# Order and waits of the last layer and of the wide layers' seams, and gate products among the last attention steps

## The edit

It has these parts; all matmuls of the kernel before are still there.

- Last layer: the half hf = 0 keeps its order; in hf = 1 each token block runs all 32 f before the next one starts. The last block of all (n = 15) does its two 512-column halves one after the other, and its row block is evicted, added, normalised and stored in halves.
- From the last layer to the second pair of wide layers: group 32's products wait for the banks they write, one by one; its weight sums and forms are made after row blocks 5, 6 and 7; ScalarE's part of row block 7 comes after group 32's P7 copy. The gscr reloads wait for the last w3 block, and the weights of group 32 are loaded behind w3.
- Between two wide layers: P1 waits for C11 only, P2 for C21; C12 comes back in three DMAs with a semaphore each; the order of the forms is another, and T2 and T4 each wait for fewer earlier forms. Some blocks have other places (OPS, OUTS, W3BLK).
- From the gate to the first wide layer: group 0's P1 waits for two banks only, the rest later.
- From attention to the gate layer: the last steps of TensorE, VectorE and ScalarE are written out, with the products of gate unit 0 (its P1 and P7 first, by w) between them; slots 14 and 15 of x1 are transposed to PSUM of their own, and the query row of slot 15 is loaded to another place ahead of time. The sums for pair 0 are made one step earlier, the forms of unit 0 after the loop.

The core of the diff:

```diff
 # last layer, TensorE
-        e.wait_ge(s["HACT"], HA(32 * rb + 31, 6))
+        e.wait_ge(s["HACT"], HA(32 * rb + 31, 5))
...
             if hf == 0:
+                for f in range(24):
+                    if f % 4 == 0:
+                        e.wait_ge(s[f"W3{f // 4}"], 16 * (rb + 1))
+                    for tb in range(4):
+                        if f == 0 and tb == 2:
+                            e.wait_ge(s["HACT"], HA(32 * rb + 31, 6))
+                        one(f, tb, 0)
+                        mm = one(f, tb, 1)
+                    mm.then_inc(s["W3MM"], 1)
...
+            for k in range(3):
+                e.wait_ge(s[f"B12R{k}"], 16 * (2 * rb + 2))
             for tb in range(4):
+                e.wait_ge(s["W3EV"], 8 * rb + tb + 1)
+                if rb == 1 and tb == 3:
+                    for oh in range(2):
+                        for f in range(32):
+                            mm = one(f, tb, oh)
+                        mm.then_inc(s["W3MM"], 1)
+                    continue
+                for f in range(32):
+                    one(f, tb, 0)
+                    mm = one(f, tb, 1)
+                    if f % 8 == 7:
+                        mm.then_inc(s["W3MM"], 1)
 # last layer, VectorE
+    def last_rows_dve(self, e):
...
+        n = 15
+        for h in range(2):
+            c = slice(512 * h, 512 * h + 512)
+            e.wait_ge(s["W3MM"], W3N(n) - 1 + h)
...
+            e.tensor_mul(out=self.y[1][:, c], in0=self.bank(6 + h), in1=self.s3b[:, c]).then_inc(s["W3EV"], 1)
+            e.wait_ge(s["W3EV"], n + 1 + h)
+            e.scalar_tensor_tensor(out=self.y[1][:, c], in0=self.x1r[1][:, c], scalar=1.0, in1=self.y[1][:, c],
...
+        for n in range(8 * rb, 8 * rb + 8):
+            if n == 15:
+                self.last_rows_dve(e)
+                break
+            self.rows_evict_dve(e, n)
+            self.rows_norm_dve(e, n)
+            if 5 <= n <= 7:
+                self.next_forms_dve(e, n - 4)
+    def next_forms_dve(self, e, tb):
...
+        whole = 28 + 12
+        if tb == 1:
+            self.s3_dve(e, 32)
+            self.s12_dve(e, 32)
+            self.s4_dve(e, 32)
+        elif tb == 2:
...
+            e.wait_ge(s["W3MM"], whole + 1)
+            e.tensor_sub(out=t1, in0=b12, in1=b11).then_inc(s["HTF"], 1)
+            e.tensor_sub(out=b12, in0=b22, in1=b12).then_inc(s["HTF"], 1)
+            e.wait_ge(s["W3MM"], whole + 2)
...
+            e.tensor_sub(out=t2, in0=b22, in1=t1).then_inc(s["HTF"], 1)
+        else:
+            e.wait_ge(s["W3MM"], whole + 3)
...
+            e.tensor_sub(out=t4, in0=b21, in1=t2).then_inc(s["HTF"], 1)
 # wide layers, TensorE: P1, P7 and P2
                     if g == 0:
-                        e.wait_ge(s["GDVE"], GD(15, 1, 7))
-                        e.wait_ge(s["GACT"], GA(15, 1, 9))
+                        e.wait_ge(s["GDVE"], GD(15, 0, 2))
+                        e.wait_ge(s["GACT"], GA(15, 1, 6))
...
                     if g % 16 == 0 and st in (1, 3):
-                        e.wait_ge(s["HACT"], HA(g - 1, 5))
+                        e.wait_ge(s["HACT"], HA(g - 1, 3))
                     if g == 32:
+                        e.wait_ge(s["W3EV"], 5)
+                        e.wait_ge(s["RB0"], 16)
+                    if g == 33:
                         e.wait_ge(s["W3EV"], 7)
-                        e.wait_ge(s["RB0"], 16)
...
+                    if g == 32:
+                        e.wait_ge(s["W3EV"], 6)
...
+                    if g % 16 == 0 and st in (1, 3):
+                        e.wait_ge(s["HACT"], HA(g - 1, 5))
 # wide layers, VectorE, after the last group of a layer
-                self.s3_dve(e, g + 1)
-                for r in ROWS:
-                    self.form_dve(e, st + 1, "T1", r)
-                self.c22_dve(e, g)
-                self.s12_dve(e, g + 1)
-                for r in ROWS:
-                    self.form_dve(e, st + 1, "T3", r)
-                self.c21_dve(e, g)
-                self.form_dve(e, st + 1, "T1", (15, 16))
-                self.form_dve(e, st + 1, "T3", (15, 16))
-                for r in ROWS:
-                    self.form_dve(e, st + 1, "T2", r)
-                self.form_dve(e, st + 1, "T2", (15, 16))
+                for name in ("T1", "T3"):
+                    for r in ROWS:
+                        self.form_dve(e, st + 1, name, r)
+                self.c22_dve(e, g)
+                self.s3_dve(e, g + 1)
+                for r in ROWS:
+                    self.form_dve(e, st + 1, "T2", r)
+                self.c21_dve(e, g)
+                for name in ("T1", "T3", "T2"):
+                    self.form_dve(e, st + 1, name, (15, 16))
+                self.s12_dve(e, g + 1)
                 self.s4_dve(e, g + 1)
 # wide layers, ScalarE
+            if g == 32:
+                self.rows_act(e, 7)
+                self.load_table(e, TAB_GELU)
 # loads
-                e.dma_start(out=self.blk[OUTS[st]["C12"]][:, 0:15, :],
-                            in_=self.b12scr[st][:, 0:15, :]).then_inc(s["B12R"], 16)
+                for k, (lo, hi) in enumerate(ROWS):
+                    e.dma_start(out=self.blk[OUTS[st]["C12"]][:, lo:hi, :],
+                                in_=self.b12scr[st][:, lo:hi, :]).then_inc(s[f"B12R{k}"], 16)
...
                 e.wait_ge(s["HMM"], HM(last, "P3"))
+                e.wait_ge(s["W37"], 16)
...
-            elif g + 1 < 64:
+            elif g + 1 < 64 and g != 31:
...
+            if g == 31:
+                load_a21(32)
+                load_a22(32)
 # attention to gate, TensorE, behind the loop over t in range(NP + 2)
+        self.pv_pe(e, NP - 1)
+        self.otrans_pe(e, 14)
+        self.xtrans_pe(e, 12)
...
+        self.gate_product_pe(e, 0, 0, "P1", 0)
+        self.wv_pe(e, 14)
+        self.otrans_pe(e, 15)
+        self.xtrans_pe(e, 13)
+        self.gate_product_pe(e, 0, 0, "P7", 0)
+        self.wv_pe(e, 15)
...
+        for name, w in GPAIRS0[2:10]:
+            self.gate_product_pe(e, 0, 0, name, w)
+        for m in (14, 15):
...
+            self.transpose_pe(e, self.x1row[m % 2], TRN["X", m], 8, self.psx[:, m % 2, :])
+        for name, w in GPAIRS0[10:]:
+            self.gate_product_pe(e, 0, 0, name, w)
```

More of the change, by code:

```diff
@@ L49 @@
 PVN = {}
+TAIL = NP + 2
 for _t in range(STEPS):
@@ L450, in attention_pe @@
         e.wait_ge(s["SM"], 6 * 16)
-        for t in range(STEPS):
+        for t in range(TAIL):
             if t < NP:
                 self.scores_pe(e, t)
[L454 to L457, removed]
+            n = TRN["P", t - 2] if t >= 2 else None
+            if t >= 2:
+                e.wait_ge(s["EXP"], t - 1)
                 if n >= 2:
                     e.wait_ge(s["TRCP"], n - 1)
[L460 to L463, removed]
+                self.transpose_pe(e, self.pb[(t - 2) % 3], n, 4 * halves(t - 2))
+            if t >= 3:
+                self.pv_pe(e, t - 3)
             for m in ending(t - 4):
[L465 to L468, removed]
+                self.otrans_pe(e, m)
             for m in ending(t - 5):
@@ L471, in attention_pe @@
             for m in ending(t - 8):
[L472 to L475, removed]
-    def gate_pe(self, e):
[L478 to L482, removed]
+                self.xtrans_pe(e, m)
@@ new lines, in xtrans_pe, with gate_product_pe @@
+    def xtrans_pe(self, e, m):
+        n = TRN["X", m]
+        e.wait_ge(self.s["X1"], m + 1)
+        e.wait_ge(self.s["TRCP"], n - 1)
+        self.transpose_pe(e, self.x1row[m % 2], n, 8)
+    def gate_product_pe(self, e, p, u, name, w):
+        s = self.s
+        raw, sums = self.gw[p % 2], self.gs[p % 2]
+        lo, hi = slice(512 * u, 512 * u + 512), slice(1024 + 512 * u, 1536 + 512 * u)
+        x, y, z = 3 * w, 3 * w + 1, 3 * w + 2
+        n = 2 * p + u
+        if name == "P1":
+            left, right, b, new = raw[:, w, 0], self.gx[:, 0:4, lo], x, True
+            if w == 0:
+                e.wait_ge(s[f"GW{p % 2}"], 16 * (p // 2 + 1))
+            if n:
+                if w == 0:
+                    e.wait_ge(s["GACT"], GA(0, n - 1, 6))
+                else:
+                    e.wait_ge(s["GDVE"], GD(0, n - 1, 2))
+        elif name == "P7":
+            left, right, b, new = sums[:, w, 2], self.gx[:, 0:4, hi], z, True
+            e.wait_ge(s["GS"], 4 * p + 4)
+            e.wait_ge(s["GTF"], 4 * u + 2)
+            if n:
+                e.wait_ge(s["GDVE"], GD(0, n - 1, 3 + w))
+        elif name == "P6":
+            left, right, b, new = sums[:, w, 1], self.gt[u]["T2"], y, False
+            e.wait_ge(s["GTF"], 4 * u + 3)
+            e.wait_ge(s["GACT"], GA(p, u, w))
+        elif name == "P2":
+            left, right, b, new = raw[:, w, 1], self.gx[:, 4:8, lo], x, False
+            e.wait_ge(s["GACT"], GA(p, u, w))
+        elif name == "P5":
+            left, right, b, new = sums[:, w, 0], self.gt[u]["T1"], y, False
+            e.wait_ge(s["GACT"], GA(p, u, 4 + w))
+        elif name == "P4":
```

(179 more changed lines are left out.)

367 lines of the change are left out of this document (156 added, 211 removed), and 4 rows, old and new, of the table SEMS.

## What the kernel has to compute

```python
kv = x @ W.T
K, V = (kv[..., :d], kv[..., d:])
attn = softmax(einsum('bqd,bkd->bqk', x, K) + causal_mask)
x = layernorm(x + (x + einsum('bqk,bkd->bqd', attn, V)))

h = silu(tlin(x, w1_w, w1_s)) * tlin(x, w2_w, w2_s)      # 1024 -> 4096
h = gelu(tlin(h, h1_w, h1_s))                            # 4096 -> 4096, exact gelu
h = gelu(tlin(h, h2_w, h2_s))                            # 4096 -> 4096
x = layernorm(x + tlin(h, w3_w, w3_s))                   # 4096 -> 1024
```

## Baseline

| | us |
|---|---|
| time, median of 3 runs | 2919.9 |
| profiled execution, its own time | 2919.89 |
| its span, core 4 | 2917.6 |
| spans of the 8 cores | 2907.1 to 2917.6 |
| TensorE matmul busy | 2795.5 (96%) |
| VectorE busy | 1038.8 (36%) |
| ScalarE busy | 739.2 (25%) |

### Its profile

One profiled execution on the slowest core, in us unless ns is written; L12 is line 12 of the kernel. 1 busy time (PEld: TensorE's weight loads), 2 busy tenths in 40 slices (PEclk: granted clock), 3 DMA queues, 4 the chain that ended last, 5 costly groups with the idle time before them and its releaser, 6 DMA issues.

```text
span 2917.6 us, 37122 instructions; the slowest of 8 cores (2907.1 to 2917.6 us)
## 1 busy us (share of the span) xinstructions
PE 2795.5 (96%) x13206; PEld 1289.0 (44%) x13474; DVE 1038.8 (36%) x1436; ACT 739.2 (25%) x1222; POOL 179.9 (6%) x344
## 2 busy tenths in 40 slices
PE   7999999988999999999999999888999999999987
PEld 2444444444444444444444444333444444444433
DVE  1334555555556552222332222034222242222212
ACT  1323333334555541111111111002111111111111
POOL 1000000000000000000000000000000000000000
PEclk9999999999999999999999999999999999999998
DMA  9512333821333355555545555954555555555471
GB/s 159 102 32 51 73 66 78 147 59 48 66 67 66 66 110 93 94 92 92 117 84 92 92 92 93 202 144 89 92 92 93 93 106 93 93 94 93 102 133 57
DMA packets 78369, 270.56 MB, mean 93 GB/s; under 512 B 9328, under 2 KB 26352, under 8 KB 68464
## 3 DMA queue, kind: packets, MB, share of 16 engines
q0 software_dynamic: 48960, 209.74, 42.9%
q1 hardware_dynamic: 29232, 58.44, 6.0%
HBM read 449.02 MB, written 28.84 MB: 164 GB/s over the span
## 4 chain that ended last, share of the span: by engine, by line
PE 90%; DVE 3%; DMA 3%; issue 2%; ACT 1%; POOL 0%; DVEq 0%; another core or an unknown queue 0%; ACTq 0%; POOLq 0%; SPq 0%
PE ps L573 52%; PE ps L519 13%; PE ps L391 8%; PE ps L413 8%; PE ps L590 5%; PE ps L426 2%; PE ps L445 1%; DMA w3b<-w3t 1%; PE psbf L397 1%; DMA xqs<-xqT 1%; DVE y L933 1%; ACT x1r L1147 1%; DVE y L936 1%; DMA xq<-xqtok 0%; DVE blk L882 0%
## 5 line engine op out<-in xcount | busy, mean ns | idle before, releaser
L573 PE MATMUL ps<-blk,hr 128*128 128x512 bf16 x7024 | 1547.4, 380 | 33.2 <-ACT blk L1126 8.9
L573 PEld LDWEIGHTS ps<-blk,hr 128*128 128x128 bf16 x7168 | 702.5, 98 | 878.1 <-issue 37.9
L590 PE MATMUL ps<-w3b,blk 128*128 128x512 bf16 x1004 | 227.3, 386 | 26.3 <-DVE y L933 14.6
L831 DVE TENSOR_TENSOR hr<-hr,hr 128x2048 bf16<-128x2048 bf16 x64 | 78.4, 1225 | 488.6 <-DMA hr<-h2w 255.6
L855 DVE TENSOR_TENSOR hp<-hp,ps 128x512 f32<-128x512 f32 x64 | 44.0, 688 | 437.6 <-PE ps L573 437.6
L590 PEld LDWEIGHTS ps<-w3b,blk 128*128 128x128 bf16 x1024 | 100.9, 99 | 152.7 <-issue 37.2
L849 DVE TENSOR_TENSOR hr<-hr,hr 128x2048 bf16<-128x2048 bf16 x64 | 78.4, 1226 | 166.1 <-PE ps L573 165.9
L413 PE MATMUL ps<-xRA,pt 128*128 128x512 bf16 x563 | 129.3, 379 | 3.5 <-DVE oacc L688 2.5
L391 PE MATMUL ps<-xTA,gx 128*128 128x512 bf16 x563 | 129.2, 379 | 1.9 <-DVE gx L744 1.2
L519 PE MATMUL ps<-gx,gw 128*128 128x512 bf16 x502 | 121.8, 383 | 0.5
L519 PE MATMUL ps<-gT,gs 128*128 128x512 bf16 x502 | 119.9, 379 | 0.5
(11 more groups left out here) (130 smaller groups left out, 2132.3 us busy)
## 6 DMA issues: line engine op xcount, KB each, us to landing
hr<-h1w POOLq DMA_DIRECT2D x128, 512.0 KB, 5.1
hr<-h2w POOLq DMA_DIRECT2D x128, 512.0 KB, 5.0
gw<-wg POOLq DMA_DIRECT2D x16, 1024.0 KB, 10.4
w3b<-w3t POOLq DMA_DIRECT2D x16, 1024.0 KB, 34.6
xq<-xqtok SPq DMA_DIRECT2D x16, 512.0 KB, 3.3
xTA<-xkT POOLq DMA_DIRECT2D x8, 1024.0 KB, 15.9
xRA<-xkR POOLq DMA_DIRECT2D x8, 1024.0 KB, 15.3
gscr<-gst SPq DMA_DIRECT2D x64, 128.0 KB, 3.4
```

The lines of the kernel that those rows point to most:

```text
L573: mm = e.matmul(self.bank(b), left[:, i, :], self.blk[ops[right]][:, i, :], start=(new and i == 0), stop=(i == 15), skip_group_check=True)
L590: mm = e.matmul(self.bank(2 * tb + oh), rows[f // 16][:, f % 16, tb * 128:(tb + 1) * 128], self.w3[W3BLK[rb][f // 8]][:, f % 8, oh * 512:( ...
L831: e.tensor_sub(out=self.hS3[:], in0=self.hA11[:], in1=self.hA21[g % 2][:]).then_inc(s["HS"], 1)
```

## Forecast, written ahead of the run

TensorE, busy 96% of the span, was taken to bound the kernel. Savings of 34 (four waits) + 12 (end of attention) + 12 (clock) + 8 (end) = 66 us gave 2919.9 - 66 = 2854 us, 2838 to 2876 in 8 of 10 cases.

## Timing with the edit

The edit saved 2.4% of the run time.

| | before, us | after, us |
|---|---|---|
| time, median of four executions | 2919.8 | 2849.9 |
| mean of the undisturbed three | 2919.2 | 2849.0 |
| ratio, 95% interval | | 0.9759 [0.9737, 0.9782] |
| profiled execution, its own time | 2919.89 | 2848.41 |
| span of the slowest core | 2917.6 (core 4) | 2846.8 (core 0) |

The 2795.5 us of TensorE in the table before are those of core 6, whose trace holds 13,206 of the 13,474 matmul records; the row above compares each core with itself, with the same number of records before and after.

What follows compares the result with a forecast made beforehand.

Steps and rivals of the forecast that it cites:

- Evictions in the last layer: In the last layer TensorE waits 15.0 us for evictions of rows; all of it was expected to go.
- The wait for the last rows at the change to the third wide layer: At the change to the second pair of wide layers, TensorE's 8.9 us wait for the last rows should nearly all go.
- The waits for w3: TensorE's waits for the w3 blocks, 7.9 us, fall to about 2 with the other loads issued behind them.
- The waits for gelu outputs between two wide layers: Waits of 7.2 us fall to about 3: first product no longer waits for C21, forms' last row still late.
- End of attention: At the end of attention, gate products between the last slots' steps fill some 12 of 17.3 us without TensorE work.
- The clock: After stalls the granted clock is lower: 2.5 us lost in one stretch, 12 us back counted over six seams.
- The end: After TensorE's last matmul, 16.5 us remain; with one row left, cut in halves, about 8.5 stay and 8 go.
- The way to the other side: ScalarE and VectorE come late at the wide layers' three seams and the clock falls there for longer, giving 2935 us.

## Afterwards

### Why the prediction was nearly right

The main cause of the measured 70 us (2919.8 to 2849.9 us, ratio 0.9759 [0.9737, 0.9782]) is the order of the last layer: with each token block of its second half run to its end, evictions no longer stop TensorE (15.0 us of waits before, none after), and only half a row block is left behind the last matmul (16.5 us from there to the end before, 8.1 after). The last layer, the change to the next wide layer and the end hold 47 of the 73 us that the cores gained on the mean. With the old order put back in the last layer of the second half of the tokens alone the kernel took 18.3 us more, in that of the first half with the change to the next wide layer 33.4 us more. The second figure holds with the loads left new; with the old loads the same order is worth 16.9 us of its stretch. The rest comes from the end of attention (put back alone: 12.3 us), the loads (7.9 us) and the seams inside the wide pairs (5.2 us, not resolved by its interval). These differences add up to more than 70 us, since order and loads depend on each other.

Point by point:

- Evictions in the last layer, 15.0 us, all to go: right. None is left, and with the old order in the second half alone 7.5 us of them were back. The Trainium skill (Perfetto Trace Analysis, "Matmuls") has independent groups of matmuls rotate over PSUM banks, so that the evacuation of one overlaps the matmuls of the next. The trace agrees that this overlap removes the wait, but the banks were the same before and after, and only the order of the groups made them overlap.
- The wait for the last rows at the change to the third wide layer, 8.9 us, nearly all to go: right on the mean, where a wait of 1.9 us for the form T3 is left, but up to 5.3 us on the slowest core. T3 comes late there because the stores of the rows landed late: before it, VectorE waits 15.5 us for them on the slowest core and 9.3 on core 4, which has no wait for T3.
- The waits for w3, 7.9 us, to about 2: better than said, 0.3 us at most. With the loads put back they were 8.2 us.
- The waits for gelu outputs between two wide layers, 7.2 us, to about 3: this step failed in what it named. The wait for C21 went wholly, but another grew in its place: the C22 sum stood on VectorE behind the forms T1 and T3, which wait for the reload of C12, and TensorE waited for it 6.6 us on the mean and up to 10.9. With 0.9 us for T3, 7.5 us were left, where these seams had 8.7 us for C21 and 2.0 for C22 before: 3.1 us gone, where 4.2 were predicted. The prediction moved the forms forward in thought without asking what they stand in front of. Moving the C22 sum ahead of T3 showed that it is the chain that limits: the wait went over to T3 (8.7 us) and the time did not fall.
- End of attention, 12 of 17.3 us: right. With this part put back alone TensorE stood still 12.1 us longer. The whole stretch of attention and gate layer lost 17.8 us, but 4.3 of them are shorter busy time, which the prediction counts under the clock, and 1.5 are a wait at the change from the gate to the first wide layer, which its sum did not have.
- The clock, 12 us: the size nearly held, in part by luck. The same matmuls kept TensorE busy for 2804.4 us before and 2789.2 after on the mean of the cores, 15.2 us less; in the middle of the first last layer the granted clock is 1.00 where it was 0.86. The prediction worked out one stretch, 2.5 us, and set 12 for six seams; measured are 4.3 us in attention and gate layer, 5.1 and 2.3 in the two last layers and 3.5 in the two pairs of wide layers.
- The end, 16.5 to 8.5 us: right, 8.1 us.
- The way to the other side, VectorE and ScalarE coming late by a product or so at the three seams of the wide layers: the lateness came, the loss did not. The waits there are 9.4 us after (6.6 for the C22 sum, 1.9 and 0.9 for T3), but the same seams had 22.3 us before (8.9 for the last rows, 8.7 for C21, 2.0 for the C22 sum and 2.7 for a copy of ScalarE). No run shows the 2935 us.

Against 66 us predicted stand 70 measured on the slowest core and 73 on the mean of the cores: 58 us of standing time where the waits, the end of attention and the end of the kernel were to give 54, and 15 us of shorter busy time where 12 were set. What the sum could not hold is that two of its terms depend on each other. In the last layer of the first half the new order alone takes 140.0 us to 123.1, the new loads alone to 143.2, both to 110.8: the loads take w3 out of the queue's way and put the stores of the rows behind 2 MB reloads, and only with the new order does TensorE wait little for those. Adding the terms came out well because both were made at once.

### What to carry to other kernels

Where matrix products of several output blocks share a loop over the inner dimension, let the blocks end at different times, one eviction apart, and keep the last block's share of the work behind the last matmul small. Before moving steps forward on a helper engine, list what stands behind them in its queue and what the tensor engine needs from there. A load moved out of one wait goes into another's queue: test it with and without the order that hides it.

### What the runs showed of the hardware

- DMAs issued by different engines held each other up. With the reloads of 2 MB issued by SyncE while the w3 blocks of GpSimd were still landing, the last of these blocks took 57.8 us to land and TensorE waited 8.2 us for w3 (means of the cores); with the reloads behind w3, 45.8 us and next to nothing. The Trainium skill (DMA: Bandwidth & Descriptors, "Issuing engines are not separate DMA queues") says that DMAs of the scalar, sync and gpsimd engines run on the same 16 DMA engines and interleave; the trace agrees.
- A small store waited for large loads issued ahead of it. With two reloads of 2 MB and weight loads still in flight, the first 512 KB store of a row block took 16.5 us to land (mean of the cores); with the loads put back, 2.9 us.
- The landing of one reload differed from core to core in one execution. At the first seam inside a pair of wide layers the third piece of the C12 reload (640 KB) took 9.7 to 14.9 us to land in the kernel after. The four cores where it took 13.8 us or more have the four longest spans (2843.1 to 2846.8 us), the three with 10.0 or less the three shortest (2832.0 to 2833.8). That is a parallel, and no run changed the landing alone.
